# A router rounded on GpSimd, a gate product moved ahead of a transposition, and output products four chunks behind

## The chip, the cores and the metric

The kernel runs on the 8 cores of one Trainium2 chip. Each core takes 8 of the 64 batches, that is 512 tokens of 256 channels, and all the weights; no core waits for another. Inside a core, five engines work from instruction streams of their own and meet at semaphores: TensorE (PE in the rows, its weight load PEld), VectorE (DVE), ScalarE (ACT), GpSimd (POOL) and SyncE (SP), which issues most transfers. The metric is the device time of the slowest core in microseconds, as a median of runs.

## What is computed

A gated cross attention block and a gated mixture of experts, in float32:

```python
x = x + tanh(g_xattn) * gamma * attention(layernorm(x), ctx, ctx)     # 8 heads over channels
h = layernorm(x)
logits = h @ gate_w.T                                                 # 32 experts, the best 8 kept
masked = softmax of the 8 best, 0 elsewhere
g, u = h @ w_gate.T, h @ w_up.T                                       # per expert, 96 inner columns
x = x + tanh(g_ffn) * sum over experts of (silu(g) * u * masked) @ w_down.T
```

## The kernel before

Float32 products run as three products of rounded parts: a value is cut into a high part in TensorE's rounded format and a low part (value minus high), and high by high, low by high and high by low are added up in PSUM. Every operand of a product therefore needs two elementwise steps on some engine, a cast and a subtraction.

The 512 tokens are 4 tiles of 128. The **attention** runs in 16 steps, four to a tile, in a loop that each engine has for itself and that is written out by hand. In a step PE computes scores (L867), VectorE takes row maxima from PSUM, four `TENSOR_REDUCE` to a step (L649), PE turns these (L900) and computes the scores again transposed and shifted (L879), ScalarE takes exponentials (L525), PE sums the values (L925), ScalarE copies the sums out (L532). Every second step PE turns the sums (L933, `turn_results`), and VectorE takes the inverse (L654) and the quotient `on` (L661). Once per tile PE turns `on` (L939, `turn_attended`), VectorE adds the residual (L670) and takes moments, and a normalised tile `fxn` comes from GpSimd for the first two tiles (L426) and from VectorE for the last two (L682). PE turns it (L945, `turn_tokens`), ScalarE rounds it (L536) and VectorE takes its low part `xl` (L688).

The **router** weights are cut into the two parts `r_hl` by VectorE in `gates_and_router`, which stands in its stream after the maxima of the fifth step: a cast (L744) and a subtraction (L746), and behind them the scalar gate `gx` (L749) that the residual needs. GpSimd meanwhile prepares the stacked keys and queries of the later tiles, clears buffers (the `MEMSET` L366 and L469) and then rounds the first eight expert chunks (`weights_hi` L431, `weights_lo` L435), in between `token_deviation` and `normalise_tokens` of the tiles (L420, L422, L426). The router's logits are four products per tile (L954), the first of them nine steps into the loop.

The **experts** are laid out as 24 chunks of 128 hidden columns over all experts. For the first six chunks the gate and up products are split into 12 units of 256 tokens (`unit_gate`, `unit_up`, six products of 256 columns each, L971); each unit has a PSUM bank for its gate and its up half. The later chunks take 512 tokens at once (`whole_chunk`, twelve products, L971). Behind the products, ScalarE takes the silu (L556), VectorE multiplies by the up half (L764) and by the routing weights (L772, giving `hf`), ScalarE rounds that (L563) and VectorE takes the low part (L756). Then `down` multiplies by the output weights (L1011): for each of four token tiles three products into the accumulators, two tiles to a bank (6 and 7). These open before the first chunk and close after the last.

PE's order is by hand. It runs the units around the end of the attention, then for the chunks 6 to 23 a `whole_chunk` and behind it the `down` of a chunk three earlier (two of them behind each of the chunks 6, 7 and 8, from `OUTPUTS`), and at the end the `down` of the last three. VectorE waits for both tiles of a bank in the last `down` and then writes `y` tile by tile (L844); SyncE sends the even tiles out and ScalarE's queue the odd ones. Expert weights pass through rings of 8 chunks; ScalarE rounds the chunks from 8 on (L546) once the `down` of the chunk eight earlier is through, and GpSimd takes their low part (L435).

Of the kernel before, what the change touches and what calls it, by code (L numbers as in the profile page):

```python
# [5 lines left out]
ALU = mybir.AluOpType  # L6
# [32 lines left out]
STAGE_RING = 8  # L39
GU_RING = 3  # L40
H_RING = 8
LAG = 3
HALVES = 6
AHEAD = 2
COLUMNS = GROUPS + TILES - 1
# [6 lines left out]
def f32(ap):  # L52
    return ap.bitcast(F32)


def flamingo_block(nc, qk_stack, k_stack, v_cols, x_rows, w_all, eye_marks, router, gates, out_rows):
    with ExitStack() as ctx:
# [205 lines left out]
            return slice(0, TOKENS) if n >= UNITS else slice(n // HALVES * L, (n // HALVES + 1) * L)  # L263


        OUTPUTS = {6: (0, 1), 7: (2, 3), 8: (4, 5)}

        def place_of(n):

# [94 lines left out]
        def _(pool):  # L364
# [48 lines left out]
            def low_queries(t):  # L413
                pool.wait_ge(q_hi_done[t - 1], 1)
                pool.tensor_tensor(q_lo[:, t - 1, :], xn[:, t - 1, :], f32(q_hi[:, t - 1, :]), ALU.subtract)\
                    .then_inc(q_lo_done, 1)

            def token_deviation(t):
                pool.wait_ge(mvf_done, t + 1)
                pool.tensor_scalar(mvf[:, t, 1:2], mvf[:, t, 1:2], EPS, None, ALU.add).then_inc(vepsf_done, 1)  # L420
                pool.wait_ge(vepsf_done, t + 1)
                pool.tensor_tensor(rstdf[:, t:t + 1], mvf[:, t, 1:2], half[:], ALU.pow).then_inc(rstdf_done, 1)  # L422
# [49 lines left out]
            low_keys(3)  # L472
            high_queries(3)
            low_queries(3)
            for it in range(0, STEPS):
                if tile_at(it, ATTENDED) is not None:
                    token_deviation(tile_at(it, ATTENDED))
                    if tile_at(it, ATTENDED) < 2:
                        normalise_tokens(tile_at(it, ATTENDED))
                if it < 2 * WEIGHT_RING:  # L480
                    (weights_lo if it % 2 else weights_hi)(it // 2)
# [138 lines left out]
        def _(dve):  # L620
# [118 lines left out]
                dve.wait_ge(wt_ready, n + 1)  # L739
                dve.tensor_copy(wb[:, n * L:(n + 1) * L], wt_ps).then_inc(wb_done, 1)  # L740

            def gates_and_router():
                dve.wait_ge(gates_in, 32)
                dve.tensor_copy(r_hl[:, :, 0, :], router_sb[:]).then_inc(rhi_done, 1)  # L744
                dve.wait_ge(rhi_done, 1)
                dve.tensor_tensor(r_hl[:, :, 1, :], router_sb[:], f32(r_hl[:, :, 0, :]), ALU.subtract)\  # L746
                    .then_inc(rlo_done, 1)
                dve.wait_ge(th_done, 1)
                dve.tensor_tensor(gx[:], th[:, 0:1], g3[:, 2:3], ALU.mult).then_inc(gx_done, 1)  # L749

# [33 lines left out]
            for it in range(FIRST, STEPS - 2):  # L784
                for j in range(JOBS):
                    if attends(it + 2):
                        maxima(it + 2, j)
                    if j == 1 and it - FIRST < TILES - 1:
                        moments(GROUPS + it - FIRST)
                    if j == 0 and pair_at(it) is not None:  # L790
                        inverse(pair_at(it))
                        divided(pair_at(it))
                    if j == 0 and tile_at(it, ATTENDED) is not None:
                        residual(tile_at(it, ATTENDED))
                    if j == 1 and tile_at(it, ATTENDED) is not None:
                        token_moments(tile_at(it, ATTENDED))
                    if j == 1 and tile_at(it, TURNED_TOKENS) is not None:
                        low_tokens(tile_at(it, TURNED_TOKENS))
                if it == 2:
                    gates_and_router()  # L800

            residual(TILES - 2)
            token_moments(TILES - 2)
# [36 lines left out]
                weighted(n)  # L840
            low_hidden(PARTS - 1)
            for t in range(TILES):
                dve.wait_ge(down_done, TILES // 2 * (CHUNKS - 1) + t // 2 + 1)
                dve.scalar_tensor_tensor(y[:, t, :], acc[t // 2][:, t % 2, :], th[:, 1:2], x1[:, t, :],  # L844
                                         ALU.mult, ALU.add).then_inc(y_done, 1)

        @block.tensor
        def _(pe):
# [135 lines left out]
            def unit_up(n):  # L984
                gate_or_up(up_ps(n), UP, chunk_of(n), tokens_of(n)).then_inc(u_ready, 1)

            def unit(n):
                unit_gate(n)
                unit_up(n)
# [12 lines left out]
                    pe.wait_ge(su_done, n - GU_RING + 1)  # L1002
                gate_or_up(up_ps(n), UP, c, tokens_of(n)).then_inc(u_ready, 1)

            def down(c):
                pe.wait_ge(hh_done, c + HALVES + 1)
                pe.wait_ge(hl_done, c + HALVES + 1)
                r = c % WEIGHT_RING
                for t in range(TILES):
                    for h, w in ((hh, w_hi), (hl, w_hi), (hh, w_lo)):  # L1010
                        last = pe.matmul(acc[t // 2][:, t % 2, :], h[:, c % H_RING, t * P:(t + 1) * P],  # L1011
                                         w[:, r, DOWN:DOWN + L], start=(c == 0 and t % 2 == 0 and w is w_hi and h is hh),
                                         stop=(c == CHUNKS - 1 and t % 2 == 1 and w is w_lo))
                    if t % 2 == 1:
                        last.then_inc(down_done, 1)
# [40 lines left out]
            unit_up(1)  # L1056
            turn_results(PAIRS - 1)
            turn_weights(0)
            turn_attended(TILES - 1)
            unit(2)  # L1060
            pe.wait_ge(wb_done, 1)
            route(TILES - 2)
            unit(3)
# [10 lines left out]
            for c in range(HALVES, CHUNKS):  # L1074
                whole_chunk(c)
                for before in OUTPUTS.get(c, (c - LAG,)):
                    down(before)
            for c in range(CHUNKS - LAG, CHUNKS):
                down(c)


# [54 lines left out]
```

## Time and profile before

| | before |
|---|---|
| median of 3 runs | 176.72 us (176.5 to 177.25) |
| the profiled execution, device time | 177.59 us |
| its longest core (core 5), first to last instruction | 175.3 us |
| its other cores | 173.8 to 174.8 us |
| PE, DVE, ACT, POOL busy on the core of the page (core 4, 174.8 us) | 95%, 79%, 57%, 47% |

The profile is of one execution, and every core of it can be read. The span of a core is some 2.3 us shorter than the device time of that execution. Times in the rows are microseconds from the start of the span of their core, so moments of two cores are compared with care.

### The profile page before, as it was taken

How to read it: one execution, taken by the hardware profiler on the slowest of the kernel's cores; microseconds unless marked ns; L12 is line 12 of the kernel's file. 1: busy time of each engine (PE TensorE's matmuls, PEld its weight loads, DVE VectorE, ACT ScalarE, POOL GpSimd, SP SyncE). 2: the span in 40 equal slices, each digit the busy share in tenths (PEclk: the TensorE clock that was granted, in tenths of full speed). 3: DMA queues.
4: the chain of work that ended last, by engine and by line, in shares of the span. 5: the costliest groups of instructions: out<-in, count | busy, mean ns of one | idle time of the engine just before them, and what ended most of it. 6: DMA issues, size and time to landing. Idle time of an engine off the chain costs nothing.

```text
span 174.8 us, 3668 instructions; the slowest of 8 cores (173.8 to 175.3 us)
## 1 busy us (share of the span) xinstructions
PE 165.8 (95%) x1340; PEld 135.5 (78%) x1340; DVE 137.6 (79%) x245; ACT 99.6 (57%) x197; POOL 82.9 (47%) x87
## 2 busy tenths in 40 slices
PE   7999999999999999899999999999999999999990
PEld 7867465655654766899998898888888888888890
DVE  6589889999899883776897676888888888888442
ACT  4557699989889876375458214444444444443210
POOL 6489999989159070100005344554545454545000
PEclk9999789999999999999999999999999999999998
DMA  5794778999602302000000611232220000000003
GB/s 139 169 247 158 218 251 284 307 390 303 214 4 67 116 2 90 4 0 2 4 0 0 180 28 66 90 90 90 94 90 0 0 0 6 2 0 0 0 0 120
DMA packets 10353, 16.71 MB, mean 96 GB/s; under 512 B 1504, under 2 KB 6880, under 8 KB 10336
## 3 DMA queue, kind: packets, MB, share of 16 engines
q1 hardware_dynamic: 9616, 15.97, 30.0%
q10 hardware_dynamic: 720, 0.53, 0.9%
q8 instruction: 10, 0.16, 0.4%
q14 instruction: 7, 0.06, 0.1%
HBM read 13.60 MB, written 0.52 MB: 81 GB/s over the span
## 4 chain that ended last, share of the span: by engine, by line
PE 72%; DVE 17%; DMA 3%; issue 2%; ACT 2%; POOL 1%; SPq 1%; DVEq 0%; ACTq 0%; POOLq 0%
PE bank L971 39%; PE bank L1011 19%; DVE mt L649 12%; PE bank L925 5%; DMA su<-in_qk_stack 3%; PE bank L879 3%; PE bank L933 1%; PE bank L867 1%; PE bank L900 1%; DVE on L661 1%; PE bank L851 1%; PE bank L954 1%; ACT summed L532 1%; DVE y L844 1%; ACT pr L525 1%
## 5 line engine op out<-in xcount | busy, mean ns | idle before, releaser
L435 POOL TENSOR_TENSOR w_lo<-ws,w_hi 128x768 fp32r<-128x768 f32 x24 | 48.3, 2015 | 53.4 <-ACT w_hi L546 52.7
L649 DVE TENSOR_REDUCE mt<-bank 128x2 fp32r<-128x512 f32 x64 | 40.8, 682 | 3.1 <-PE bank L867 2.6
L971 PE MATMUL bank<-xh,w_hi 128*128 128x512 f32 (+1 forms) x120 | 42.6, 355 | 0.0
L971 PE MATMUL bank<-xl,w_hi 128*128 128x512 f32 (+1 forms) x120 | 41.8, 348 | 0.0
L971 PE MATMUL bank<-xh,w_lo 128*128 128x512 f32 (+1 forms) x120 | 41.7, 348 | 0.0
L556 ACT ACTIVATE sl<-bank 128x512 f32<-128x512 f32 (+1 forms) x30 | 15.1, 512 | 39.7 <-PE bank L971 39.7
L525 ACT ACTIVATE pr<-bank 128x512 f32<-128x512 f32 x64 | 35.1, 598 | 3.9 <-PE bank L879 3.3
L772 DVE TENSOR_TENSOR hf<-su,wb 128x512 f32<-128x512 f32 (+1 forms) x30 | 37.1, 1241 | 0.1
L764 DVE TENSOR_TENSOR su<-sl,bank 128x512 f32<-128x512 f32 (+1 forms) x30 | 17.3, 578 | 16.7 <-issue 8.4
L1011 PE MATMUL bank<-w_lo,ks 128*128 128x256 f32 x96 | 26.9, 280 | 0.0
L1011 PE MATMUL bank<-w_hi,qs 128*128 128x256 f32 x96 | 26.9, 280 | 0.0
L1011 PE MATMUL bank<-w_hi,ks 128*128 128x256 f32 x96 | 26.9, 280 | 0.0
L971 PEld LDWEIGHTS bank<-xh,w_hi 128*128 128x128 f32 x120 | 22.6, 188 | 3.2 <-issue 0.8
L971 PEld LDWEIGHTS bank<-xh,w_lo 128*128 128x128 f32 x120 | 22.6, 188 | 3.1
L756 DVE TENSOR_TENSOR qs<-hf,ks 128x512 fp32r<-128x512 f32 (+1 forms) x30 | 22.2, 744 | 3.0 <-ACT ks L563 1.9
L971 PEld LDWEIGHTS bank<-xl,w_hi 128*128 128x128 f32 x120 | 22.6, 188 | 2.2
L563 ACT CAST ks<-hf 128x512 fp32r<-128x512 f32 (+1 forms) x30 | 15.9, 534 | 11.9 <-DVE hf L772 11.9
L867 PE MATMUL bank<-ks,qs 32*128 32x256 f32 x128 | 18.9, 337 | 1.2 <-DVE mt L649 0.8
L925 PE MATMUL bank<-pr,vals 128*32 128x256 f32 x256 | 18.0, 401 | 0.9 <-DVE xl L688 0.9
L1011 PEld LDWEIGHTS bank<-w_hi,ks 128*128 128x128 f32 x96 | 18.1, 188 | 0.8
L1011 PEld LDWEIGHTS bank<-w_hi,qs 128*128 128x128 f32 x96 | 18.0, 188 | 0.8
L1011 PEld LDWEIGHTS bank<-w_lo,ks 128*128 128x128 f32 x96 | 18.1, 188 | 0.0
(97 smaller groups left out, 215.1 us busy)
## 6 DMA issues: line engine op xcount, KB each, us to landing
ws<-in_w_all SPq DMA_DIRECT2D x24, 384.0 KB, 3.5
vals<-in_v_cols SPq DMA_DIRECT2D x3, 512.0 KB, 6.1
ks<-k_hi SPq DMA_DIRECT2D x6, 128.0 KB, 3.8
qs<-q_hi SPq DMA_DIRECT2D x6, 128.0 KB, 2.9
su<-in_qk_stack SPq DMA_DIRECT2D x4, 128.0 KB, 4.8
xin<-in_x_rows SPq DMA_DIRECT2D x4, 128.0 KB, 5.5
knat<-in_k_stack SPq DMA_DIRECT2D x3, 128.0 KB, 5.9
vals<-in_v_cols SPq DMA_DIRECT2D x1, 384.0 KB, 6.3
```

Of the source, the lines that this page charges most:

```text
L435: pool.tensor_tensor(w_lo[:, c % WEIGHT_RING, :], ws[:, c % STAGE_RING, :], f32(w_hi[:, c % WEIGHT_RING, :]), ALU.subtract).then_inc(w_lo_ ...
L525: act.activation(pr[:, s % SCORE_RING, TURNED[p]], st_ps[n % BANKS], ACT.Exp, scale=SCALE)\
L556: act.activation(sl[:, place_of(n)], gate_ps(n), ACT.Silu).then_inc(sl_done, 1)
L563: act.copy(hh[:, c % H_RING, tokens_of(n)], hf[:, place_of(n)]).then_inc(hh_done, 1)
L649: dve.tensor_reduce(mt2[:, s % SCORE_RING, :, row], s_ps[(JOBS * s + j) % BANKS], AX_X, ALU.max, negate=True).then_inc(max_done, 1)
L756: dve.tensor_tensor(hl[:, c % H_RING, tokens_of(n)], hf[:, place_of(n)], f32(hh[:, c % H_RING, tokens_of(n)]), ALU.subtract).then_inc(hl_d ...
L764: dve.tensor_tensor(su[:, place_of(n)], sl[:, place_of(n)], up_ps(n), ALU.mult).then_inc(su_done, 1)
L772: dve.tensor_tensor(hf[:, place_of(n)], su[:, place_of(n)], wb[:, tokens_of(n)], ALU.mult).then_inc(hf_done, 1)
L867: last = pe.matmul(s_ps[m % BANKS][:, a, :], qs[rows_of(j), s, a * P:(a + 1) * P], ks[rows_of(j), s, :], start=True, stop=True)
L925: last = pe.matmul(pv_ps[QUAD * j:QUAD * (j + 1), :], vals[:, t, a, s % GROUPS * JOBS + j, :], pr[:, s % SCORE_RING, j, a, :], start=(a == ...
L971: last = pe.matmul(ps, w[:, r, col], x[:, k, tokens], start=(k == 0 and w is w_hi and x is xh), stop=(k == KT - 1 and w is w_lo))
L1011: last = pe.matmul(acc[t // 2][:, t % 2, :], h[:, c % H_RING, t * P:(t + 1) * P], w[:, r, DOWN:DOWN + L], start=(c == 0 and t % 2 == 0 and ...
```

## The change

Three edits. GpSimd takes over the two steps on the router, behind `low_queries(3)` and ahead of its first expert chunk; VectorE keeps `gx` alone. On PE the gate half of unit 2 moves ahead of `turn_attended` of the last tile, and its up half stays behind it. `LAG` becomes 4: chunk 8 is followed by one `down` rather than two, each later chunk by the `down` of the chunk four before it, and the last four are run by tiles, first tiles 0 and 1 of all four chunks, then tiles 2 and 3; VectorE's wait for `y` is adapted.

```diff
-LAG = 3
+LAG = 4
-        OUTPUTS = {6: (0, 1), 7: (2, 3), 8: (4, 5)}
+        OUTPUTS = {6: (0, 1), 7: (2, 3), 8: (4,)}
@@ GpSimd
+            def high_router():
+                pool.wait_ge(gates_in, 32)
+                pool.tensor_copy(r_hl[:, :, 0, :], router_sb[:]).then_inc(rhi_done, 1)
+
+            def low_router():
+                pool.wait_ge(rhi_done, 1)
+                pool.tensor_tensor(r_hl[:, :, 1, :], router_sb[:], f32(r_hl[:, :, 0, :]), ALU.subtract)\
+                    .then_inc(rlo_done, 1)
             low_queries(3)
+            high_router()
+            low_router()
             for it in range(0, STEPS):
@@ VectorE
-            def gates_and_router():
-                dve.wait_ge(gates_in, 32)
-                dve.tensor_copy(r_hl[:, :, 0, :], router_sb[:]).then_inc(rhi_done, 1)
-                dve.wait_ge(rhi_done, 1)
-                dve.tensor_tensor(r_hl[:, :, 1, :], router_sb[:], f32(r_hl[:, :, 0, :]), ALU.subtract)\
-                    .then_inc(rlo_done, 1)
+            def attention_gate():
                 dve.wait_ge(th_done, 1)
                 dve.tensor_tensor(gx[:], th[:, 0:1], g3[:, 2:3], ALU.mult).then_inc(gx_done, 1)
@@ VectorE, the outputs
-                dve.wait_ge(down_done, TILES // 2 * (CHUNKS - 1) + t // 2 + 1)
+                dve.wait_ge(down_done, TILES // 2 * (CHUNKS - LAG) + LAG * (t // 2 + 1))
@@ TensorE
-            def down(c):
+            def down(c, tiles=range(TILES)):
-                for t in range(TILES):
+                for t in tiles:
             turn_weights(0)
+            unit_gate(2)
             turn_attended(TILES - 1)
-            unit(2)
+            unit_up(2)
             for c in range(HALVES, CHUNKS):
                 whole_chunk(c)
                 for before in OUTPUTS.get(c, (c - LAG,)):
                     down(before)
-            for c in range(CHUNKS - LAG, CHUNKS):
-                down(c)
+            for tiles in ((0, 1), (2, 3)):
+                for c in range(CHUNKS - LAG, CHUNKS):
+                    down(c, tiles)
```

VectorE's stream before, around the router, between two maxima of the attention loop (line numbers of the kernel before):

```order
L744 CAST r_hl<-router_sb 128x2x32
L746 TENSOR_TENSOR r_hl<-router_sb,r_hl 128x2x32
L749 TENSOR_TENSOR gx<-th,g 128x1
L649 TENSOR_REDUCE mt<-bank 128x2
L654 RECIPROCAL rec<-bank 128x16
```

GpSimd's stream of the change from the last query part to the first moments of a token tile (lines shifted by the edit: L420 and L424 are the router, L440 and L444 the expert chunks, L429 to L435 the deviation and `fxn` of tile 0):

```order
L415 TENSOR_TENSOR q_lo<-xn,q_hi 128x256
L420 CAST r_hl<-router_sb 128x2x32
L424 TENSOR_TENSOR r_hl<-router_sb,r_hl 128x2x32
L440 CAST w_hi<-ws 128x768
L444 TENSOR_TENSOR w_lo<-ws,w_hi 128x768
L440 CAST w_hi<-ws 128x768
L444 TENSOR_TENSOR w_lo<-ws,w_hi 128x768
L440 CAST w_hi<-ws 128x768
L444 TENSOR_TENSOR w_lo<-ws,w_hi 128x768
L429 TENSOR_SCALAR mvf<-mvf 128x1
L431 TENSOR_TENSOR rstdf<-mvf,half 128x1
L435 TENSOR_SCALAR fxn<-x,mvf,rstdf 128x256
```

The two router instructions have left VectorE and stand on GpSimd with six expert instructions between them and `fxn` of tile 0.

PE's stream before, where the attention ends and unit 2 begins (`bank2` is the bank of unit 2):

```order
L933 MATMUL bank7<-consts,summed 128x128 x4
L963 MATMUL bank6<-consts,wx 128x128 x2
L939 MATMUL bank7<-consts,on 128x128 x2
L971 MATMUL bank2<-xh,w_hi 128x256
L971 MATMUL bank2<-xl,w_hi 128x256
```

The same place in the change (lines shifted by the edit):

```order
L939 MATMUL bank7<-consts,summed 128x128 x4
L969 MATMUL bank6<-consts,wx 128x128 x2
L977 MATMUL bank2<-xh,w_hi 128x256
L977 MATMUL bank2<-xl,w_hi 128x256
L977 MATMUL bank2<-xh,w_lo 128x256
L977 MATMUL bank2<-xh,w_hi 128x256
L977 MATMUL bank2<-xl,w_hi 128x256
L977 MATMUL bank2<-xh,w_lo 128x256
L945 MATMUL bank7<-consts,on 128x128 x2
```

Six products now stand between the turned sums and the turn of `on`, which waits for VectorE.

## Rows read from the trace of the kernel before

**Rows 1.** The page, core 4: the chain that ended last, shares of the span.
```profile
PE 72%; DVE 17%; DMA 3%; issue 2%; ACT 2%; POOL 1%; SPq 1%; DVEq 0%; ACTq 0%; POOLq 0%
```

**Rows 2.** Spans of all cores, with the mean granted clock of TensorE.
```profile
core 4: 174.8 us, clock 0.986
core 5: 175.3 us, clock 1.000
```

**Rows 3.** Core 5, chain of waits in order of time: start, us, what.
```profile
24.82 1.21 DVE r_hl L744
```

**Rows 4.** Core 5, timeline: start, us, engine, line, operation, shapes.
```profile
24.73 1.28 DVE L744 CAST r_hl<-router_sb 128x64 fp32r<-128x64 f32 x1
25.01 0.96 POOL L469 MEMSET qs<- 128x1024 f32 x1
25.03 0.66 PE L933 MATMUL bank<-consts,summed 128*128 128x128 f32 x4
27.01 0.24 DVE L654 RECIPROCAL rec<-bank 128x16 f32<-128x16 f32 x1
```

**Rows 5.** Core 4, timeline of the same place.
```profile
25.02 0.20 DVE L744 CAST r_hl<-router_sb 128x64 fp32r<-128x64 f32 x1
25.30 0.66 PE L933 MATMUL bank<-consts,summed 128*128 128x128 f32 x4
26.24 0.24 DVE L654 RECIPROCAL rec<-bank 128x16 f32<-128x16 f32 x1
```

**Rows 6.** Core 4, a stretch: us, PE, PEld, DVE, ACT, POOL busy, granted clock, DMA.
```profile
20.00:23.00 3.00, 3.00 (x27) 1.51 (x19) 1.54 (x3) 1.80 (x6) 2.92 (x5) 0.50 0.95 330
```

**Rows 7.** Core 5, groups by line and shape: busy us, mean ns | idle before.
```profile
L415 POOL TENSOR_TENSOR q_lo<-xn,q_hi 128x256 fp32r<-128x256 f32 x3 | 2.2, 733 | 0.2
L452 POOL CAST ident<-consts 128x128 fp32r<-128x128 f32 x1 | 0.3, 289 | 0.0
L382 POOL TENSOR_TENSOR shift<-minus,rstd 128x2 f32<-128x2 f32 x1 | 0.2, 195 | 0.1
```

**Rows 8.** Core 5, timeline of tile 0's `fxn` and what follows it.
```profile
38.42 1.24 POOL L426 TENSOR_SCALAR fxn<-x,mvf,rstdf 128x256 f32<-128x256 f32 x1
41.38 0.44 PE L945 MATMUL bank<-consts,fxn 128*128 128x128 f32 x2
43.09 1.07 PE L925 MATMUL bank<-pr,vals 128*32 128x256 f32 x16 [0.43 <-DVE xl L688]
```

**Rows 9.** Core 5, chain of waits around the last turn of `on`.
```profile
70.28 0.45 PE bank L933 x4
...
71.49 0.44 PE bank L939 x2
71.92 1.37 PE bank L971 x12
...
75.16 0.22 PE bank L945 x2
```

**Rows 10.** Core 5, timeline of VectorE in that stretch.
```profile
74.14 0.41 DVE L682 TENSOR_SCALAR fxn<-x,mvf,rstdf 128x256 f32<-128x256 f32 x1 [0.36 <-POOL rstdf L422]
```

**Rows 11.** Core 5, timeline of the end.
```profile
158.24 2.20 POOL L435 TENSOR_TENSOR w_lo<-ws,w_hi 128x768 fp32r<-128x768 f32 x1 [2.03 <-ACT w_hi L546]
158.64 2.34 DVE L772 TENSOR_TENSOR hf<-su,wb 128x512 f32<-128x512 f32 x1
...
165.33 0.40 PE L971 MATMUL bank<-xh,w_lo 128*128 128x512 f32 x1
...
168.40 0.69 DVE L756 TENSOR_TENSOR qs<-hf,ks 128x512 fp32r<-128x512 f32 x1 [0.69 <-ACT ks L563]
...
170.69 1.66 DVE L844 SCALAR_TENSOR_TENSOR y<-bank,th,x 128x256 f32<-128x256 f32 x4 [1.60 <-PE bank L1011]
...
171.08 0.28 PE L1011 MATMUL bank<-w_lo,ks 128*128 128x256 f32 x1
```

**Rows 12.** Core 5, the transfers that send the output, issue to landing.
```profile
DMA to landing us min/median/max: 2.5/2.5/2.7
```

More of the change, by code:

```diff
@@ L799, in _ @@
                 if it == 2:
-                    gates_and_router()
+                    attention_gate()
             residual(TILES - 2)
```

## The prediction

> **What bounds the kernel now.** I read the page's chain first. It lies on PE for 72% and on VectorE for 17% of the span [rows 1], so the question for each edit is whether it touches the chain where it stands. In order of time the chain shows three stretches. Up to about 60 us it alternates between VectorE's maxima and PE, with VectorE's own instructions in a row for much of it, the router's cast among them [rows 3]. From there to the last `down` it is PE alone, with one hole at the last turn of `on` [rows 9]. The last microseconds are VectorE's four `y` and the transfers behind them [rows 11, 12]. The three edits stand one in each.
>
> Then I read the cores one by one, since the slowest core is the time. In this execution core 5 is the longest at 175.3 us at full clock, and core 4 is next at 174.8 us with a mean clock of 0.986 [rows 2]. Core 4 lost it early: from 20 to 23 us its granted clock is 0.50, the lower level of 1.2 GHz, and VectorE is busy 1.54 us of 3.00 [rows 6]. I call such a core dipped. What the first edit is worth differs between the two kinds.
>
> **The router's two steps leave VectorE.** On core 5 the cast of 64 columns takes 1.28 us, and a GpSimd `MEMSET` runs beside it until 25.97, when the cast is about to end [rows 4]. On core 4, which arrives after its clears, the same cast takes 0.20 us [rows 5]. So most of core 5's cast is a wait for GpSimd, and leaving it out is worth much there and little on a dipped core. What is late next, once the cast is gone, are the turned sums that the inverse L654 reads. On core 5 L933 ends at 25.03 + 0.66 = 25.69, so the inverse can start at about 25.73 in place of 27.01: **1.28 us** [rows 4]. On core 4 L933 ends at 25.96 and the inverse moves from 26.24 to 26.00: **0.24 us** [rows 5]. The loop behind it is one chain of maxima and products, which I take to move with it.
>
> The Trainium skill (SBUF — State Buffer, Who interferes with whom) says that VectorE and GpSimd share one pair of ports as an exclusive lock, which an instruction holds to its end, so the order of issue decides who is blocked. By that rule the 1.28 us are a collision and not the price of the step; the two cores' rows agree. If the 1.28 us were the price of the step on every core, all cores would gain it and the sum would be that of the first rival below.
>
> **The same two steps on GpSimd.** No row shows them there. The cast of 128 columns takes 0.29 us, and a subtraction 0.20 us at 2 columns and 0.73 us at 256 [rows 7]; for 64 columns I estimate 0.24 us and, on the line between the two, 0.33 us, with a gap of some 0.05 us: **0.6 us**, between 0.4 us and 1.3 us (the latter if the cast is held up as it was on VectorE). What queues behind the two steps on GpSimd is three expert chunks, whose products come after the attention, and then `fxn` of tile 0, whose row shows no idle time ahead of it [rows 8], so it comes later by all that is added. It ends now at 38.42 + 1.24 = 39.66 and would end at 40.26. PE turns it at 41.38 now, and would want it at 40.10 [rows 8]. PE then waits about 0.2 us, in front of its next products. But it waits again, for `xl`, 0.43 us before L925 [rows 8], and that pause swallows the 0.2 us; at 1.3 us of price, 0.9 us would be late and some 0.45 us lost. A dipped core moves only by 0.24 us; with the same distance of 41.38 - 39.66 = 1.72 us it keeps 1.72 - 0.24 - 0.6 = 0.9 us there. I take nothing for this and keep 0.45 us for the range.
>
> **The gate of unit 2 ahead of the last turn.** PE has nothing from 70.28 + 0.45 = 70.73 to 71.49, 0.76 us, while VectorE computes inverse and quotient. Six of the twelve products of unit 2, half of 1.37 us, are 0.69 us and fit [rows 9]. The gate half needs only weights and a bank that are ready well before; L939 still starts at about 71.49, so the tile behind it is not delayed. The next wait is new: PE would reach L945 at 75.16 - 0.69 = 74.47, but `fxn` of the last tile comes at 74.14 + 0.41 = 74.55, plus some 0.04 for the signal [rows 9, 10]. PE waits 0.1 us, and of the edit remains **0.57 us**, on every core; bounds 0.4 and 0.69. From there the routing of the last two tiles hangs on that turn and moves with it.
>
> **Outputs four behind, by tiles.** The same products stand behind the last `whole_chunk`, plus one `down` more, and PE's end stays where the sum of its work puts it. Before, `y` starts at 170.69, when the first bank is closed, and the four end at 172.35; PE ends at 171.08 + 0.28 = 171.36. Then two of the `y` are long done and the other two run from 171.40, at the pitch of (1.66 - 0.48) / 3 = 0.39 us, to about 172.27 [rows 11]: 0.08 us. Two transfers in place of four crowd the end; those take 2.5 to 2.7 us to land [rows 12], so up to 0.2 us more. I take **0.15 us**, between -0.1 (next part) and 0.3.
>
> This edit has a new wait. The last chunk's low part must be there when PE begins its tiles 0 and 1, now 30 products behind the last up product, not 36. A product of 256 columns is 1.37 / 12 = 0.114 us [rows 9], one of 512 twice that. From the start of that up product at 165.33, 0.23 us and 30 times 0.114 us make 3.65 us; the low part ends 168.40 + 0.69 - 165.33 = 3.76 us after the same start [rows 11]. The margin of 0.6 us that there was is spent, and PE may stop for 0.1 us, with nothing but the last products and `y` behind it.
>
> **The sum.** Core 5: 175.3 - 1.28 - 0.57 - 0.15 = 173.3. Core 4: 174.8 - 0.24 - 0.57 - 0.15 = 173.84. A dipped core now sets the end, and the execution goes from 177.59 to about 176.1, with the 2.3 us around the span: 1.5 us. The median of the runs lies 0.87 us below this execution. Its slowest core is then not as late as core 5 was, so that the step from that core to a dipped one is smaller: between 1.0 us, if a dipped core was already last, and 1.5 us. I take 1.2 us: **175.5 us**, 0.7% less.
>
> **Rivals.**
> - *All cores gain the full cast*, since no dipped core is near the end: 1.28 + 0.57 + 0.15 = 2.0 us, 174.7 us. For it: core 5 was the last before. Against: core 4 is 0.5 us behind it and can't follow. Chance 0.20.
> - *The router's gain is paid back* on GpSimd or elsewhere in the loop, and the gate and the end alone remain: 0.57 + 0.15 = 0.7 us, 176.0 us; this holds also where a dipped core is last both times and its 0.24 us is lost. For it: GpSimd has no pause ahead of `fxn` of tile 0, and PE takes its work in order. Against: the 0.43 us pause behind it. Chance 0.24.
> - *Slower*: the last chunk's low part. If a GpSimd low part of weights still runs while VectorE makes the last `hf`, this takes 2.34 us as beside L435, in place of some 0.69 us [rows 11]: 1.65 us, of which PE's spent margin hides nothing. With a dipped core, -0.24 - 0.57 + 1.65 gives 0.84 us more, 177.6 us. It decides from any overlap at all; but the last low part of weights is through at 160.44, 4.9 us ahead of the last up product, and keeps its distance. Chance 0.06.
>
> **How the numbers follow.** My forecast, 175.5 us, gets 0.50; its own range is 175.2 to 175.9. The range of 8 in 10 reaches from 174.6, the first rival, to 176.4, the second rival with 0.45 us lost. Half a percent, 0.88 us, is about what a measurement of this kernel can tell from no change: 175.84 us. Most of the forecast and the first rival lie under it, the second rival within, so faster 0.68, within 0.27, slower 0.05.
>
> **What would show it.** In the profile of the changed kernel, VectorE's next maxima should follow `gx` at once, and the inverse should come about 0.04 us after L933 on every core; late cores should be those with the low clock at 20 us. The two router rows on GpSimd should add up to 0.6 us, and PE's idle time before the turn of `fxn` of tile 0 should be some 0.2 us with no loss of VectorE behind it. PE's hole before the last turn of `on` should shrink from 0.76 us to under 0.1 us, with about 0.1 us before the turn of the last `fxn`. Of the four `y`, two should be done before PE ends, and the last should follow PE's end by 0.9 us. The prediction falls if the lowest clock is granted on no core or at another place, if GpSimd's router steps take over 1 us, or if PE stops ahead of the last chunk's products.

## The result and the profile after

The changed kernel takes 176.36 us (median), beside 177.1 us for the kernel before in the same comparison: a ratio of **0.9935, 95% interval 0.9908 to 0.9962**. That is 0.65%, or 1.15 us (0.7 to 1.6 us within the interval), a little more than the half percent that a measurement can tell. The medians take in every execution, also a few in a slow state, which a ratio here leaves out, so that the two medians are only 0.74 us apart. The forecast was 1.2 us less; its 175.5 us started from a median of 176.72 us, and the kernel before came out 0.4 us longer in this comparison.

The profiled execution takes 175.77 us. The spans and mean granted clocks of three cores, beside [rows 2]:

```profile
core 0: 172.9 us, clock 1.000
core 2: 173.6 us, clock 0.987
...
core 7: 172.1 us, clock 1.000
```

Core 2 is now the longest of the eight, and the only one whose clock fell while PE still had work. Its stretch from 18 to 22 us shows where (columns as in [rows 6]):

```profile
18.00:20.00 2.00, 1.90 (x20) 1.27 (x23) 1.78 (x4) 1.84 (x5) 1.83 (x5) 0.69 0.59 197
20.00:22.00 2.00, 2.00 (x24) 0.83 (x16) 0.83 (x2) 1.03 (x4) 1.92 (x4) 0.50 1.03 227
```

The granted clock is 0.50 from 20 to 22 us, and VectorE is busy for 0.83 us of these 2.00: it waits for PE's products. Core 4 of the kernel before showed the same [rows 6].

**Around the router.** The timeline of VectorE and of PE's turned sums (L939) on core 6, at full clock, and then VectorE on core 2 (start, us, engine, line, operation, shapes, idle time ahead):

```profile
24.36 0.15 DVE L755 TENSOR_TENSOR gx<-th,g 128x1 f32<-128x1 f32 x1
24.65 0.66 PE L939 MATMUL bank<-consts,summed 128*128 128x128 f32 x4
24.70 0.69 DVE L660 TENSOR_REDUCE mt<-bank 128x2 fp32r<-128x512 f32 x1 [0.19 <-PE bank L873]
25.35 0.26 DVE L665 RECIPROCAL rec<-bank 128x16 f32<-128x16 f32 x1
```

```profile
24.71 0.15 DVE L755 TENSOR_TENSOR gx<-th,g 128x1 f32<-128x1 f32 x1
...
25.70 0.26 DVE L665 RECIPROCAL rec<-bank 128x16 f32<-128x16 f32 x1
```

The inverse starts 0.99 us after `gx` on both. Before, it started 27.01 - 24.73 = 2.28 us after the start of the cast on core 5 [rows 4] and 26.24 - 25.02 = 1.22 us on core 4 [rows 5]. A full-clock core gains 1.29 us there and a dipped one 0.23 us. On core 6 the inverse starts 0.04 us after L939 ends at 25.31, as on all eight cores. The maxima L660 don't follow `gx` at once: they wait 0.19 us for PE's scores and end at 25.39, so that VectorE itself is free for the inverse at about the same moment.

The two steps on GpSimd, and what follows from them for tile 0, on core 0 (the first two rows are each of one line: duration three times, then the start; the others a timeline):

```profile
L420 POOL CAST r_hl<-router_sb x1: 234/234/234, 28.7 to 28.7; 128x64 fp32r<-128x64 f32 x1
```

```profile
L424 POOL TENSOR_TENSOR r_hl<-router_sb,r_hl x1: 322/322/322, 29.1 to 29.1; 128x64 fp32r<-128x64 f32 x1
```

```profile
38.36 1.24 POOL L435 TENSOR_SCALAR fxn<-x,mvf,rstdf 128x256 f32<-128x256 f32 x1
...
39.75 0.41 PE L951 MATMUL bank<-consts,fxn 128*128 128x128 f32 x2 [0.18 <-POOL fxn L435]
...
41.24 1.07 PE L931 MATMUL bank<-pr,vals 128*32 128x256 f32 x16 [0.28 <-DVE xl L699]
```

They take 0.23 and 0.32 us. PE waits 0.18 us for `fxn` of tile 0, and its next pause, ahead of L931, shrinks from 0.43 us [rows 8] to 0.28 us: two parts of one wait.

**Around the gate half.** The chain of waits on core 6, which answers to [rows 9]:

```profile
69.11 0.22 PE bank L969 x2
69.33 0.69 PE bank L977 x6
70.02 0.32 PE bank L945 x2
...
72.54 0.43 DVE fxn L693
72.96 0.14 issue
73.10 0.41 PE bank L951 x2
73.51 1.42 PE bank L977 x12
```

The six products fill the hole ahead of `on` (L945). In its place the chain leaves PE for VectorE and GpSimd, returns with `fxn` at 72.97, and the turn L951 follows 0.14 us later.

**The end.** First VectorE, then PE on core 2, beside [rows 11]:

```profile
165.44 0.69 DVE L762 TENSOR_TENSOR qs<-hf,ks 128x512 fp32r<-128x512 f32 x1 [0.69 <-ACT ks L574]
167.28 0.88 DVE L850 SCALAR_TENSOR_TENSOR y<-bank,th,x 128x256 f32<-128x256 f32 x2 [1.14 <-PE bank L1017]
170.16 0.88 DVE L850 SCALAR_TENSOR_TENSOR y<-bank,th,x 128x256 f32<-128x256 f32 x2 [2.00 <-PE bank L1017]
```

```profile
165.93 0.28 PE L1017 MATMUL bank<-w_hi,qs 128*128 128x256 f32 x1
166.05 0.28 PE L1017 MATMUL bank<-w_lo,ks 128*128 128x256 f32 x1
166.28 0.36 PE L1017 MATMUL bank<-w_hi,ks 128*128 128x256 f32 x1
166.47 0.28 PE L1017 MATMUL bank<-w_hi,qs 128*128 128x256 f32 x1
```

Two `y` are over 2 us before the others. But PE stops ahead of the last chunk's products: the low part `qs` ends at 166.13, the products start at 166.05, 166.28 and 166.47, and not 0.12 us apart. The transfers, beside [rows 12]:

```profile
DMA to landing us min/median/max: 2.1/2.2/2.4
```

**Where the time went.** I cut each core's trace at the same marks, on all eight cores of both kernels. Medians, in us; all cores agree to 0.05 us but where a range is given:

| stretch | before | after |
|---|---|---|
| first instruction to the cast (before) or `gx` (after), full clock | 23.4 to 24.7 | 23.2 to 24.4 |
| from there to the first inverse, full clock | 2.26 | 0.98 |
| the same, dipped | 1.22 to 1.41 | 0.99 |
| first inverse to the last turned sums | 43.13 | 43.16 |
| turned sums to the last turn of `on` | 1.37 | 1.37 |
| turn of `on` to the turn of the last `fxn` | 3.50 to 3.56 | 3.21 |
| that turn to the last 512-wide product | 90.33 | 88.95 |
| that product to PE's end | 6.03 | 7.70 |
| PE's end to the last `y` | 0.99 | 0.92 |
| last `y` to the last instruction, mean of eight | 2.79 | 2.62 |

The last 512-wide product comes 1.38 us earlier since one `down` more, 1.41 us, now stands behind it; of the 7.70 - 6.03 = 1.67 us, 0.27 us remain as a loss. The first row is the widest. It isn't the clock alone: cores at full clock differ by over a microsecond before any edited instruction has run. The experiments come back to it.

### The profile page after: what moved, and what is told of

The parts are those of the page before. It is cut to its first block, busy times and chain, and to the rows that moved or that the text cites. A ratio compares the mean times of both kernels' runs of the same rounds, so it can differ in the third digit from the quotient of the medians.

```text
span 173.6 us, 3672 instructions; the slowest of 8 cores (172.1 to 173.6 us)
## 1 busy us (share of the span) xinstructions
PE 165.6 (95%) x1340; PEld 135.3 (78%) x1340; DVE 137.4 (79%) x243; ACT 100.0 (58%) x197; POOL 84.3 (49%) x89
## 4 chain that ended last, share of the span: by engine, by line
PE 73%; DVE 16%; DMA 3%; ACT 2%; issue 2%; POOL 2%; SPq 1%; DVEq 0%; ACTq 0%; POOLq 0%
PE bank L977 38%; PE bank L1017 20%; DVE mt L660 11%; PE bank L931 5%; PE bank L885 3%; DMA su<-in_qk_stack 3%; PE bank L906 1%; PE bank L939 1%; PE bank L873 1%; PE bank L857 1%; DVE on L672 1%; ACT summed L543 1%; DVE x L681 1%; ACT pr L536 1%; DVE st L686 1%
## 5 line engine op out<-in xcount | busy, mean ns | idle before, releaser
L444 POOL TENSOR_TENSOR w_lo<-ws,w_hi 128x768 fp32r<-128x768 f32 x24 | 49.2, 2052 | 50.8 <-ACT w_hi L557 50.1
L660 DVE TENSOR_REDUCE mt<-bank 128x2 fp32r<-128x512 f32 x64 | 40.9, 681 | 3.6 <-PE bank L873 3.2
L778 DVE TENSOR_TENSOR hf<-su,wb 128x512 f32<-128x512 f32 (+1 forms) x30 | 40.4, 1351 | 0.1
L762 DVE TENSOR_TENSOR qs<-hf,ks 128x512 fp32r<-128x512 f32 (+1 forms) x30 | 18.9, 634 | 3.0 <-ACT ks L574 1.9
L931 PE MATMUL bank<-pr,vals 128*32 128x256 f32 x256 | 18.0, 401 | 0.9 <-DVE xl L699 0.9
```

Source lines behind the costliest of these rows:

```text
L444: pool.tensor_tensor(w_lo[:, c % WEIGHT_RING, :], ws[:, c % STAGE_RING, :], f32(w_hi[:, c % WEIGHT_RING, :]), ALU.subtract).then_inc(w_lo_ ...
L660: dve.tensor_reduce(mt2[:, s % SCORE_RING, :, row], s_ps[(JOBS * s + j) % BANKS], AX_X, ALU.max, negate=True).then_inc(max_done, 1)
L762: dve.tensor_tensor(hl[:, c % H_RING, tokens_of(n)], hf[:, place_of(n)], f32(hh[:, c % H_RING, tokens_of(n)]), ALU.subtract).then_inc(hl_d ...
L778: dve.tensor_tensor(hf[:, place_of(n)], su[:, place_of(n)], wb[:, tokens_of(n)], ALU.mult).then_inc(hf_done, 1)
L931: last = pe.matmul(pv_ps[QUAD * j:QUAD * (j + 1), :], vals[:, t, a, s % GROUPS * JOBS + j, :], pr[:, s % SCORE_RING, j, a, :], start=(a == ...
```

## The experiments

**Each edit alone.** The prediction's terms are 1.28 us for the router on full-clock cores and 0.24 us on dipped ones, 0.57 us for the gate half on all, and 0.15 us for the end. The trace of the change had been read before these runs, so their expectations start from less for the gate half and from nothing for the end. Rival: the parts pay each other back, or the gain comes from another edit than I say. The first kernel has only the router on GpSimd:

```diff
             low_queries(3)
+            high_router()
+            low_router()
...
             def gates_and_router():
-                dve.wait_ge(gates_in, 32)
-                dve.tensor_copy(r_hl[:, :, 0, :], router_sb[:]).then_inc(rhi_done, 1)
...
                 dve.wait_ge(th_done, 1)
```

> Only the router's two steps move to GpSimd. My theory: 1.25 us on a core at full clock (first inverse 0.98 us after the start of gx), 0.23 us on a core whose clock falls near 20 us; the time falls by 0.3 to 1.2 us, ratio about 0.995. Rival (the gain is paid back behind GpSimd): the stretch from the first inverse to the last turned sums grows from 43.13 us to 43.6 us or more and the ratio is 0.998 or above.

Measured: 176.53 us, ratio 0.9944 [0.9908, 0.9981]. The median of the cores at full clock goes from 173.7 to 172.8 us, that of the dipped ones (here and below: cores whose mean granted clock is under 0.992) from 174.2 to 173.8 us. Such numbers of cores, here and below, are of the executions that the ratio counts. From `gx` to the inverse it is 0.99 us at full clock, and from the inverse to the turned sums 43.17 us: nothing is paid back behind GpSimd.

The second has only the gate half:

```diff
             turn_weights(0)
-            turn_attended(TILES - 1)
-            unit(2)
+            unit_gate(2)
+            turn_attended(TILES - 1)
+            unit_up(2)
```

> Only the gate half of unit 2 moves ahead of the last turn of on. My theory: that turn keeps its place 1.37 us behind the last turned sums; the turn of the last fxn comes 3.21 us behind it in place of 3.55, since fxn ends 3.06 us behind it, so 0.34 us on every core; ratio 0.998. Rival (the prediction's 0.57 us): 2.98 us, ratio 0.9968.

Measured: 176.72 us, ratio 0.9987 [0.9949, 1.0025], which can't be told from no change. The trace can tell it: from the turn of `on` to that of the last `fxn` it takes 3.21 us on every core, in place of 3.50 to 3.56. The gate half is worth 0.29 to 0.34 us, and full-clock cores stand at 173.4 us, 0.3 less.

The third has only the outputs four behind and by tiles:

```diff
-LAG = 3
+LAG = 4
...
+            for tiles in ((0, 1), (2, 3)):
+                for c in range(CHUNKS - LAG, CHUNKS):
+                    down(c, tiles)
```

> Only the outputs four chunks behind, the last four by tiles. My theory: from the turn of the last fxn to PE's end 0.30 us more than the 96.36 us before, from there to the end of the span 0.25 us less, so nothing: ratio 1.000. Rival (the prediction's 0.15 us gained): ratio 0.999 and PE's end at most 0.1 us later. The two differ in the trace rather than in the ratio.

Measured: 178.04 us as the median of all twelve executions, 176.52 us as that of the seven that the ratio counts, ratio 0.9999 [0.9957, 1.0041]; full-clock cores at 173.7 us, as before. PE's end is 7.66 to 7.71 us behind the last 512-wide product. The edit is worth nothing that can be measured.

The fourth has the router and the gate half, without the third edit:

```diff
 LAG = 3
...
+            high_router()
+            low_router()
...
+            unit_gate(2)
             turn_attended(TILES - 1)
+            unit_up(2)
```

> Router and gate half moved, the end as before. My theory: as fast as the whole change within 0.1 us (the end gives and takes the same), 1.57 us less than before on a core at full clock, 0.57 us on one whose clock falls; ratio about 0.993. Rival (the end is worth 0.15 us): 0.1% slower than the whole change.

Measured: 176.86 us, ratio 0.9982 [0.9949, 1.0016], where 0.993 was expected. By the ratio alone, two edits would be worth less than one of them. But the full-clock cores stand at 172.2 us, as far down as with all three edits (172.3 us). What differs is how many cores are dipped: 3.6 of eight per run here, against 1.67 with all three edits, 1.9 with the router alone, and 2.8 in the kernel before. The slowest core is a dipped one in each of the ten executions that the ratio counts. That the number of dipped cores makes the difference is my explanation, which these runs don't show; the next experiments try it.

**The clock itself.** In step 0 of the loop, PE runs two idle products at each of two places, to no purpose but to stay busy; their results are unused. I made it four and then six. If the time hangs on the dips, fewer dips make the changed kernel faster without touching an edit.

```diff
-AWAKE = (20, 12, 4, 6, 2)
+AWAKE = (20, 12, 4, 6, 4)
```

> The whole change with four idle products in place of two at each of the two places of step 0 (0.23 us of PE more at each, results unused). My theory: cores whose clock falls near 20 us set the time of the changed kernel. If the extra products keep the clock up, cores at the lower clock become rarer than the 1.7 per run of the changed kernel, full-clock cores stay at 172.3 to 172.6 us, and the time falls towards the two runs without any such core, 175.0 to 175.2 us: ratio about 0.99. Rival (the late cores are late for another reason, such as their inputs): ratio as of the change, 0.9935, or worse by the products.

Measured: 175.39 us, ratio 0.986 [0.9818, 0.9902]; 0.2 dipped cores per run, full-clock cores at 172.3 us.

```diff
-AWAKE = (20, 12, 4, 6, 2)
+AWAKE = (20, 12, 4, 6, 6)
```

> As before with six idle products at each place (0.46 us more at each). My theory: fewer clock falls still, but part of the products now stand in the way of the maxima of steps 2 and 3, so full-clock cores lose 0.1 to 0.5 us; ratio 0.990 to 0.993. Rival (the clock does not hang on them): as many falls, and the time above that of the change by what full-clock cores lose.

Measured: **175.09 us, ratio 0.9851 [0.9818, 0.9884]**, in six runs without one dipped core. The windows of core 2, in the stretch in which core 2 of the changed kernel had dipped:

```profile
18.00:20.00 2.00, 2.00 (x27) 1.33 (x27) 1.99 (x4) 2.00 (x5) 1.88 (x4) 1.00 0.76 230
20.00:22.00 2.00, 2.00 (x31) 1.39 (x24) 1.75 (x3) 1.97 (x7) 1.92 (x4) 1.00 1.02 357
```

The dips are gone, and the changed kernel is now 1.5% below the kernel before in place of 0.65%.

Then I asked what these products give by themselves, on the kernel before, where the same line was changed:

> The kernel before with two more pairs of idle products in step 0 and nothing else changed (their results are unused). Theory one, the idle products only take the dips of the clock away and cost nothing: full-clock cores stay at 173.7 us, no core is dipped, and the time falls only by what a dipped core was longer than a full-clock one, ratio 0.992 to 0.997. Rival, the idle products also delay or relieve something on every core: full-clock cores move from 173.7 us by more than 0.2. Second rival, the whole gain of the version with the three edits and the idle products comes from the idle products: ratio below 0.989.

Measured: 177.53 us, ratio 1.0017 [0.9981, 1.0052], with 0.5 dipped cores per run where the kernel before had 2.5 beside it. So the first theory falls as I put it: most dips go, and the time stays. The second rival falls too, as the idle products by themselves give nothing. VectorE's timeline on core 5 tells why:

```profile
23.14 1.16 DVE L744 CAST r_hl<-router_sb 128x64 fp32r<-128x64 f32 x1
```

A core that doesn't dip runs into the cast's long wait, and one that dips passes it. From the first maxima to the inverse, a core of the kernel before takes 14.48 + 2.27 = 16.75 us at full clock and 15.92 + 1.24 = 17.16 us dipped: the dip costs 0.4 us there. With the router on GpSimd it is 14.47 + 0.98 = 15.45 against 15.92 + 0.99 = 16.91 us, 1.46 us on core 2 of the changed kernel, and 1.15 to 1.46 us on the eleven cores of all its variants that fell once and briefly; on cores where the clock stays low for longer it is 2.4 us or more. Six idle products at each place make the stretch up to `gx` 0.14 us longer on each core, 14.62 for 14.48 us; four cost nothing there (14.48 us). That the full-clock cores rose from 173.7 to 174.0 us, as the first rival would have it, isn't explained by that, since the cast's wait swallows the 0.14 us; why they rose is open. One core in this profile, core 1, fell earlier, ahead of the added products, and is the longest:

```profile
12.00:14.00 2.00, 2.00 (x11) 1.87 (x10) 1.92 (x4) 0.81 (x2) 1.74 (x5) 0.56 0.88 226
14.00:16.00 2.00, 2.00 (x11) 1.55 (x10) 0.98 (x3) 1.28 (x3) 2.00 (x4) 0.50 0.68 230
```

Over all profiles of this study, of 72 cores without the added products 21 fell to 0.50 somewhere between 16 and 24 us, 3 earlier and 1 later, at 41.6 us; of 40 cores with them none fell there, and 2 earlier.

**The wait for the last `fxn`.** Is PE really standing still ahead of the turn, or does it come late itself? Two idle products, 0.23 us, were put ahead of that turn:

```diff
             pe.wait_ge(x1_done, TILES)
+            keep_awake(2)
```

> The whole change with two idle products (0.23 us, results unused) between unit 3 and the turn of the last fxn. My theory: PE waits there for fxn, some 0.35 us, so the products cost nothing: the turn of the last fxn stays 3.21 us behind the turn of on. Rival (PE is busy until then, and the missing part of the 0.57 us went into PE's own work): 3.44 us.

Measured on the profile of its one execution (175.1 us): the turn comes 3.12 us after that of `on`, in place of 3.21. On core 2:

```profile
72.67 0.40 PE L857 MATMUL bank<-nothing 128*128 128x256 f32 x2
72.94 0.44 PE L951 MATMUL bank<-consts,fxn 128*128 128x128 f32 x2
```

The added work costs nothing and gains 0.09 us. PE had been waiting, and a PE that comes straight from products starts the turn 0.06 us after `fxn` ends, one that stood still 0.15 us.

**The loss at the end.** If PE's stop costs the 0.27 us, an order that lets the last low part arrive should give it back. First a mixed order, in which tiles 2 and 3 of the first of the four chunks go ahead of tiles 0 and 1 of the last:

```diff
-            for tiles in ((0, 1), (2, 3)):
-                for c in range(CHUNKS - LAG, CHUNKS):
-                    down(c, tiles)
+            last = CHUNKS - 1
+            for c in range(CHUNKS - LAG, last):
+                down(c, (0, 1))
+            down(CHUNKS - LAG, (2, 3))
+            down(last, (0, 1))
+            for c in range(CHUNKS - LAG + 1, CHUNKS):
+                down(c, (2, 3))
```

> The whole change, but tiles 2 and 3 of chunk 20 stand ahead of tiles 0 and 1 of chunk 23, so PE reaches the last chunk's hidden values six products later. My theory: PE's stop of 0.11 us ahead of them goes, and from the last up product to PE's end it takes 7.60 us in place of 7.71; the first two y still end before PE. Rival (the 0.3 us lost at the end are the pace of the products, not the wait): 7.70 us.

Measured: 7.51 us from the last 512-wide product to PE's end, in place of 7.70, with the stop gone; `y` keeps its 0.92 us. The one execution took 180.59 us, set by core 5, whose clock was down from 11 to 28 us, so that its time says nothing of the edit. Then the last four chunk by chunk, as before the change, but still four behind:

```diff
-            for tiles in ((0, 1), (2, 3)):
-                for c in range(CHUNKS - LAG, CHUNKS):
-                    down(c, tiles)
+            for c in range(CHUNKS - LAG, CHUNKS):
+                down(c)
```

> All three edits, but the last four down are run chunk by chunk, as before, and not by tiles. If the order by tiles costs PE the 0.27 us that it loses at the end, the time from the start of the last up product to PE's end is 6.03 + 1.41 = 7.44 us in place of 7.70, and the last y ends 0.99 us behind PE's end in place of 0.92: a net gain of some 0.2 us on every core over the order by tiles. If the loss belongs to the lag of four itself, it stays at 7.70. The mixed order gave 7.51, between the two.

Measured in one execution (177.56 us): 7.51 us again, and the last `y` 0.99 us behind PE's end, the four in one row, here on core 0:

```profile
168.08 1.66 DVE L850 SCALAR_TENSOR_TENSOR y<-bank,th,x 128x256 f32<-128x256 f32 x4 [3.08 <-PE bank L1017]
```

The order by tiles costs 7.70 - 7.51 = 0.19 us through the stop and gives back 0.07 us at `y`. The other 0.07 us (7.51 against 6.03 + 1.41 = 7.44) go with the lag of four in any order: the products there start 0.1187 us apart and not 0.1173. Why is open.

**All that helped, together.** Two kernels were run beside the idle products on the kernel before: router and gate half with six idle products at each place, and all three edits with these, the mixed order and the two products ahead of the last turn.

```diff
-AWAKE = (20, 12, 4, 6, 2)
+AWAKE = (20, 12, 4, 6, 6)
...
 LAG = 3
```

> Router and gate edit with the idle products, the outputs three behind as before. Without dipped cores the edits add up undisturbed: 1.25 from the router and 0.34 from the gate off 173.7 gives 172.1 to 172.2 us on every core; with all three edits it was 172.3 to 172.4. If the tail is worth nothing, ratio equal to that of all three edits with idle products (0.985) within 0.002; if the tail edit costs the 0.1 to 0.2 us that single cores show, 0.001 lower; if it gains the 0.15 us forecast, 0.001 higher.

Measured: 175.28 us, ratio 0.9894 [0.9852, 0.9935]. In one of the six executions, of 177.99 us, core 4 fell at 10 us; the other five have a median of 175.02 us, 0.07 us from that of all three edits with the idle products, 175.09 us. The two ratios differ by more, as the kernel before stood at 177.01 us in the one comparison and at 177.77 in the other. The third edit is worth nothing that can be measured here either. Beside the idle products on the kernel before, which ran in the same comparison, router and gate half are worth 0.9894 against 1.0017, or 1.2%, with some half percent of uncertainty: more than the 0.65% of the change, whose cores dip. Per full-clock core it is 174.0 - 172.4 = 1.6 us, the sum of 1.29 and 0.34 us.

```diff
-AWAKE = (20, 12, 4, 6, 2)
+AWAKE = (20, 12, 4, 6, 6)
...
             pe.wait_ge(x1_done, TILES)
+            keep_awake(2)
...
+            down(CHUNKS - LAG, (2, 3))
+            down(last, (0, 1))
```

> All three edits with the idle products of step 0, the last output products in the mixed order and two idle products ahead of the turn of the last normalised tile. 172.35 less 0.2 for the mixed order less 0.09 for the turn: 172.1 us on every core, time about 174.9 us, ratio 0.983 to 0.985. If either small gain is lost again behind it, 172.3 us and 0.985 to 0.986.

Measured: 175.14 us, ratio 0.9891 [0.9854, 0.9927]. From the first inverse to the end of the span this kernel takes 147.60 us, median of eight cores, and the changed one with nothing but the six idle products 147.82 us: 0.2 us of the expected 0.29 us are there, and the time of the slowest core doesn't show them. Its cores:

```profile
core 5: 171.8 us, clock 0.996
core 6: 172.3 us, clock 1.000
core 7: 173.6 us, clock 0.998
```

Core 7 is 1.8 us behind core 5 with the clock at full level on both. The chain of waits of core 7, and then of core 5, near its beginning:

```profile
1.64 6.19 DMA sl<-in_qk_stack
7.83 0.02 issue
7.86 0.91 ACT part_k L503 x2
```

```profile
2.09 4.26 DMA su<-in_qk_stack
6.35 0.02 issue
6.38 0.51 ACT part_k L503
```

The first keys and queries land at 7.83 us on the one and at 6.35 on the other, and what ScalarE has left to do then makes the rest: the first maxima stand at 10.42 and 8.63 us, and from there the two cores keep their distance. In this execution, which has no dip, the slowest core is the one that got its first data last.

The fastest kernel found is therefore the changed one with six idle products at each place, and the two small gains on top show in the trace but are lost in this spread.

## Why the prediction came out as it did

**The router: right, on both kinds of core.** The step said 1.28 us at full clock and 0.24 us on a dipped core, with the inverse right behind the turned sums; the trace shows 1.29 and 0.23 us, with the inverse 0.04 us after the turned sums on every core, and the kernel with this edit alone shows it without the others. One sign failed to come: the next maxima follow `gx` not at once but some 0.19 us later, as PE's scores are then what VectorE waits for. The first rival, in which all cores gain the full cast, fails with the 0.23 us of core 2. By the rule of the Trainium skill that the prediction weighed (SBUF — State Buffer, Who interferes with whom), this is a collision; the trace agrees, at 1.28 against 0.20 us [rows 4, 5]; the last section has the same for 32 casts.

**The same steps on GpSimd: right.** Estimated 0.24 and 0.33 us, measured 0.23 and 0.32 (0.234 to 0.242 and 0.318 to 0.324 over the eight cores). PE's wait for `fxn` of tile 0 was put at 0.2 us and is 0.18, and the 0.43 us pause behind it gives back 0.15. The second rival, in which the loop pays the gain back, fails with 43.16 us against 43.13.

**The gate half: the mechanism was right, and the term was mis-sized, 0.29 to 0.34 us in place of 0.57.** The step let PE reach the turn at 75.16 - 0.69 = 74.47 and start 0.04 us after `fxn`. Both numbers were wrong. The chain of [rows 9] begins a piece where it takes over from the one before it, not where the instruction started. PE's timeline of the same core has both turns themselves:

```profile
70.56 0.38 PE L963 MATMUL bank<-consts,wx 128*128 128x128 f32 x2
71.49 0.44 PE L939 MATMUL bank<-consts,on 128*128 128x128 f32 x2 [0.55 <-DVE on L661]
...
74.99 0.38 PE L945 MATMUL bank<-consts,fxn 128*128 128x128 f32 x2
```

So PE reaches the turn at 74.99 - 0.69 = 74.30 and not at 74.47, and it starts 0.15 us after `fxn` ends and not 0.04, since it had been standing still (0.06 with products right ahead of it). PE stands for 0.40 us in place of 0.12, and on this core 0.69 - 0.40 = 0.29 us remain; on the cores with 3.55 us before it is 0.34. The hole ahead of `on` was misread in the same way: of the 0.76 us PE spends the first part on L963 and stands idle for 0.55 us. That did no harm, as these products of 0.28 us start some 0.12 us apart, each before the one ahead of it ends: the turn of `on` still starts 1.37 us behind the turned sums.

**The end: nothing in place of 0.15 us.** The gain at `y` was right (0.07 for 0.08), and that at the transfers lies near its bound: 2.79 - 2.62 = 0.17 us in the mean of eight, though cores of one kernel differ by up to 0.5 us there. The stop of PE was seen as a risk of 0.1 us and taken at zero in the sum, and the prediction named it as a sign of being wrong. It came: its gap is 0.11 us on core 2, and with the slow restart behind it, 0.19 us. The 0.07 us of slower pace wasn't seen. 0.27 - 0.07 - 0.17 is about zero, between the bounds of -0.1 and 0.3 that the step set. The third rival didn't come: the last `hf` takes 0.68 us on core 2, with no weights' low part beside it.

**The slowest core: right that it is a dipped one, with a gap beside it.** The step expected that a full-clock core would set the end before and a dipped one after, at 173.84 us; in the profiled execution it is core 2 at 173.6 us. For the profiled execution it expected 176.1 us, and it took 175.77. What the step didn't see is why core 5 was the longest before: its first maxima stand at 10.26 us, those of the other full-clock cores at 8.89 to 9.86 us. It was late from its first transfers on, before the router. The count of dipped cores and the landing of the first transfers spread the time of an execution by more than the smaller edits are worth, and with a median of the kernel before of 177.1 us the changed one, at 176.36 us, came out above the forecast's own 175.2 to 175.9 us and just under the 176.4 us that ends the range of 8 in 10, while the ratio gives the difference that was forecast.

The smaller gate term and the lost end take about 0.4 us off the sum, so that with the terms as measured the same working gives some 0.8 us, which the interval of 0.7 to 1.6 us holds as well. That the difference came out at 1.15 us, so close to 1.2 us, is in part luck, and may owe something to the dips: the runs of the changed kernel have 1.67 dipped cores each, those of the kernel before 2.8 in the comparison of the single edits, and how much of the 1.15 us hangs on that wasn't separated.

## What to carry to other kernels

Before adding up gains, sort the cores of one trace by what makes each late (here the first transfer, the clock, a collision) and cost each edit for each kind: an edit that helps the quick cores alone, or idle products that help the dipped ones alone, moves the time only as far as the next kind allows. Here removing the collision raised the price of a dip from 0.4 us to between 1.2 and 1.5 us, and only then did the idle products pay. Take the moment at which an engine reaches a wait from its timeline and not from the chain, and count the slower start of an engine that has been standing.

## What the runs showed of the hardware that was not expected

- **One wait for two clears.** GpSimd's two `MEMSET` only write, and a cast of 64 columns on VectorE waits for both, though the first ends under it. Of 32 casts in four kernels with the router on VectorE (the kernel before, the gate half alone, the end alone, the idle products alone) 21 waited through the second clear, 1.13 to 1.29 us; 9 came at their end or later, 0.18 to 0.40 us. Two got in between the clears, with 0.26 and 0.38 us, and there it was the second clear that took longer, 1.00 us in place of 0.95. Core 1 of the kernel with the gate half alone, VectorE and then GpSimd:

```profile
23.80 0.38 DVE L744 CAST r_hl<-router_sb 128x64 fp32r<-128x64 f32 x1
```

```profile
23.18 0.95 POOL L366 MEMSET ks<- 128x1024 f32 x1
24.08 1.00 POOL L469 MEMSET qs<- 128x1024 f32 x1
```

- **The clock falls on single cores.** In the same program, at the same place, one core is granted 0.50 and its neighbour 1.00. With two or four more idle products at each of two places the falls between 16 and 24 us were gone (21 of 72 cores without, none of 40 with); falls between 9 and 13 us, which come ahead of the places, stayed (3 of 72 and 2 of 40). Why some cores fall and others don't, with the same work, is open.
- **A standing PE starts later.** The same turn follows the end of `fxn` by 0.15 us after a wait and by 0.06 us behind products; a stop of 0.11 us ahead of the last chunk's products cost 0.19 us.
- **The price of 64 columns on GpSimd** is 0.23 us for a cast and 0.32 us for a subtraction. On VectorE the same cast took 0.18 to 0.40 us on the nine cores on which no clear stood in its way, and the subtraction behind it 0.22 to 0.24 us, once 0.38 us.
